# GpSimd scales a unit's probabilities in two instructions, one per arm, where it was one

## The edit

The one instruction that multiplies both arms of a unit (`p` is 128 x 2 x span) by the two reciprocals of each row becomes two, one for each arm (128 x span), with one reciprocal per row. The flag is raised by the second alone.

```diff
             def normalise(it, u):
                 pool.wait_ge(rec_ready.sem, rec_ready.at(it, u + 1))
                 p = probs(u)
-                pool.tensor_tensor(p, p, rec[:, u % 2].unsqueeze(2).to_broadcast([P, 2, span(u)]), ALU.mult)\
-                    .then_inc(normed.sem, 1)
+                for a in range(2):
+                    ins = pool.tensor_tensor(p[:, a], p[:, a], rec[:, u % 2, a:a + 1].to_broadcast([P, span(u)]), ALU.mult)
+                ins.then_inc(normed.sem, 1)
```

## The computation

```python
nq = rms(layernorm(x) @ w_cq);  q = [nq @ w_dq_nope, rope(nq @ w_dq_rope)]
a1 = softmax(causal(q @ k1.T * scale)) @ v1      # arm 0: latent keys
a3 = softmax(causal(q @ kw.T * scale)) @ vw      # arm 1: own keys of each head
a2 = softmax(q @ ks.T * scale) @ vs              # 32 selected tokens
x  = x + (g0 * a1 + g1 * a2 + g2 * a3) @ w_proj
x  = x + experts(layernorm(x))                   # 64 experts, routed by groups of sorted scores
```

## The kernel as it stood

| what | value |
|---|---|
| median of three runs | 2329.15 us |
| the profiled execution's own time | 2327.86 us |
| its span in the trace | 2326.1 us |
| TensorE matmul busy | 2154.2 us, 93% |
| TensorE weight load busy | 1477.6 us, 64% |
| VectorE busy | 1793.7 us, 77% |
| ScalarE busy | 1339.6 us, 58% |
| GpSimd busy | 1085.4 us, 47% |
| of that the multiplication by the reciprocals, into `prob` | 624.4 us, 480 instructions |
| mean granted TensorE clock | 0.98 of full speed |

### Its profile

One profiled execution on the slowest core, in us unless ns is written; L12 is line 12 of the kernel. 1 busy time (PEld: TensorE's weight loads), 2 busy tenths in 40 slices (PEclk: granted clock), 3 DMA queues, 4 the chain that ended last, 5 costly groups with the idle time before them and its releaser, 6 DMA issues.

```text
span 2326.1 us, 46903 instructions
## 1 busy us (share of the span) xinstructions
PE 2154.2 (93%) x15920; PEld 1477.6 (64%) x15920; DVE 1793.7 (77%) x3830; ACT 1339.6 (58%) x3489; POOL 1085.4 (47%) x873
## 2 busy tenths in 40 slices
PE   5799999999999999999999999999999979968999
PEld 3566666666666666666666666666666634423898
DVE  4467768886888688768877897799778749989565
ACT  2466666656665666566656666666666557835000
POOL 1355455544554455445444444444445547747200
PEclk9799999999999999999999999999999989989999
DMA  4000000000000000000000000000000063413775
GB/s 111 1 2 1 1 6 4 1 5 6 4 2 5 6 4 2 4 6 4 2 4 8 2 2 5 8 2 2 4 8 2 1 198 153 169 78 115 250 229 167
DMA packets 35157, 91.86 MB, mean 39 GB/s; under 512 B 6032, under 2 KB 11792, under 8 KB 34640
## 3 DMA queue, kind: packets, MB, share of 16 engines
q1 hardware_dynamic: 21456, 52.94, 7.4%
q10 hardware_dynamic: 13440, 35.66, 3.9%
HBM read 47.43 MB, written 39.58 MB: 37 GB/s over the span
## 4 chain that ended last, share of the span: by engine, by line
PE 38%; issue 22%; POOL 17%; DVE 16%; ACT 5%; DMA 1%; POOLq 0%; SPq 0%; ACTq 0%; DVEq 0%
POOL prob L461 12%; PE banks L983 7%; PE banks L1001 5%; PE banks L1348 4%; ACT prob L651 4%; PE banks L1019 3%; POOL qk L467 3%; PE banks L894 2%; PE banks L898 2%; DVE nmax L1518 2%; PE banks L905 1%; DVE parts L1874 1%; PE banks L1326 1%; DVE parts L1875 1%; DVE qT L1908 1%
## 5 line engine op out<-in xcount | busy, mean ns | idle before, releaser
L461 POOL TENSOR_TENSOR prob<-prob,rec 128x768 f32<-128x768 f32 (+3 forms) x480 | 624.4, 1302 | 575.9 <-DVE rec L1527 575.9
L651 ACT ACTIVATE prob<-banks,nmax 128x384 f32<-128x384 f32 (+3 forms) x960 | 507.2, 537 | 224.9 <-DVE nmax L1518 223.7
L1518 DVE TENSOR_REDUCE nmax<-banks 128x2 f32<-128x768 f32 (+3 forms) x512 | 417.8, 816 | 90.2 <-PE banks L983 87.8
L1001 PEld LDWEIGHTS banks<-cst,prob 128*128 128x128 f32 x2496 | 293.3, 142 | 193.2 <-issue 118.7
L1001 PE MATMUL banks<-cst,prob 128*128 128x128 f32 x2496 | 360.8, 277 | 27.5 <-POOL prob L461 25.5
L983 PE MATMUL banks<-k1T,qT 128*128 128x128 f32 (+3 forms) x1024 | 375.5, 449 | 0.0
L983 PE MATMUL banks<-k3T,qT 128*128 128x128 f32 (+3 forms) x1024 | 360.3, 434 | 0.0
L467 POOL TENSOR_TENSOR qk<-ra,rb 128x512 f32<-128x512 f32 x128 | 171.2, 1337 | 202.0 <-DVE rb L1403 202.0
L983 PEld LDWEIGHTS banks<-k3T,qT 128*128 128x128 f32 x1024 | 185.4, 191 | 101.6 <-issue 61.2
L1527 DVE RECIPROCAL rec<-den 128x2 f32<-128x2 f32 x512 | 81.2, 159 | 212.6 <-ACT prob L651 170.4
L651 ACT ACTIVATION_READ_ACCUMULATOR prob<-banks,nmax 128x1 f32 x960 | 195.2, 203 | 0.0
(11 more groups left out here) (282 smaller groups left out, 4074.6 us busy)
## 6 DMA issues: line engine op xcount, KB each, us to landing
hidden_dram<-v ACTq DMA_DIRECT2D x32, 512.0 KB, 2.6
hidden_dram<-pTo ACTq DMA_DIRECT2D x32, 512.0 KB, 2.6
qk<-hidden_dram SPq DMA_DIRECT2D x22, 512.0 KB, 3.9
k3T<-hidden_dram SPq DMA_DIRECT2D x22, 512.0 KB, 4.3
pTo<-hidden_dram SPq DMA_DIRECT2D x20, 512.0 KB, 3.6
x2dram<-attT SPq DMA_DIRECT2D x8, 256.0 KB, 2.0
wide<-in_w_up SPq DMA_DIRECT2D x1, 1024.0 KB, 4.8
wide<-in_w_gt SPq DMA_DIRECT2D x1, 1024.0 KB, 6.9
```

Source lines behind the costliest of these rows:

```text
L461: pool.tensor_tensor(p, p, rec[:, u % 2].unsqueeze(2).to_broadcast([P, 2, span(u)]), ALU.mult)\
L651: ins = act.activation(probs(u)[:, a], score_tiles(u)[:, a], ACT.Exp, bias=nmax[:, u % 2, a:a + 1], accum_out=den[:, u % 2, a:a + 1])
L1001: mm = pe.transpose(turn_tiles(u)[:, a, tile(kb)], probs(u)[:, a, tile(kb)], ident)
L1518: dve.tensor_reduce(nmax[:, u % 2], score_tiles(u), AX.X, ALU.max, negate=True).then_inc(maxed.sem, 1)
```

## On the chip

The edit hardly moved the run time (+0.49%).

The changed kernel takes 2339.85 us (median of six runs, 2337.63 to 2341.48) where the kernel before takes 2328.86 (six runs): 11.0 us more, a ratio of 1.0049 with a 95% interval of 1.0036 to 1.0062. It is slower by half a percent, clear of the spread of the runs.

What follows compares the result with a forecast made beforehand. The prediction took TensorE's fixed order of matmuls to set the pace, with GpSimd's scaling finished 0.15 us later per unit. Growing waits gave 5 to 14 us, of which it took 10, for 2339 us, range 2328 to 2355.

Steps and rivals of the forecast that it cites:

- The cost of a unit: GpSimd's scaling as two halves: fixed cost about 0.19 us, less 0.04 overlap, so 0.15 us more per unit.
- No gain in return: Splitting GpSimd's scaling wins nothing, since the flag still waits for the second arm.
- GpSimd's idle time holds the extra work: GpSimd, idle half the time, easily holds 77 us more work for 512 units.
- How many turns pay: TensorE's waits ended by the scaling, 34 matmul and 57 weight-load, grow 0.15 us each: 5 to 14 us, 10 taken.
- The upper bound: Scaling's 12% of the chain, about 280 us, is some 215 units; at 0.15 us each, 32 us.
- The way to the other side: GpSimd's two-dimensional form falls from 1.67 to 1.4 ns a column: kernel about 2322 us; chance of faster 0.11.

## Afterwards

### Why the prediction was right

The main cause of the loss: GpSimd's second instruction raises the flag of each unit (one head and 128 queries) later, by 0.15 us at 402 of 512 units and by more at the rest, and TensorE stands waiting for that flag about once in every group of 16 units, 33 of 34 times before the change at a wide unit (768 or 1024 columns), where the delay goes into the span: the waits at wide units grew by 9.0 us in all, where the two traces' spans differ by 9.4. With one scaling per unit as before, a tiny product of 128x1 elements put ahead of the flag gave the same loss (2340.3 us against 2329.9 before); the same product put behind the flag gave none (2329.95), though GpSimd was as busy.

- **The cost of a unit.** The prediction took the fixed cost of an instruction from the kernel before, 0.19 us as the difference between two halves and one whole, and took off 0.04 us, because an instruction starts that much before the record of the one ahead ends: 0.15 us. Measured: 2.04 us for a unit of 1024 columns that took 1.89, 1.18 for one of 512 that took 1.04. Right for 402 of the 512 units. At 110 the pair grew by more, up to 0.75 us, so that the mean is 0.21 and GpSimd's added work 106 us, not the 77 forecast. What the sum left out: a second instruction that begins while VectorE has one with two operands in SBUF under way ends only after it. With a tiny product of 128x1 elements as the second instruction this held at each of the 148 units at which it could be read (it then ended 0.05 to 0.07 us after VectorE's). The Trainium skill says in "GPSIMD Engine Reference", Instruction dispatch, that each of the engine's cores goes on to the next instruction as soon as it has done its share; the overlap of 0.04 us in the trace agrees with that.
- **No gain in return.** The prediction said that nothing is won as long as the flag waits for the second arm. That held, and its other half too: with a flag for each arm, so that TensorE turns the first arm while the second is scaled, the same GpSimd instructions took 2325.03 us against 2328.27, 0.17% faster than before the change.
- **GpSimd's idle time holds the extra work.** Right: the tiny product behind the flag cost nothing at 1209.6 us of busy time, where the kernel before had 1085.4.
- **How many turns pay.** The prediction counted the waits that the scaling had ended before (34 for matmuls, 57 for weight loads), let each grow by 0.15 us, and had 5 to 14 us; it expected some turns to become late and some slack to give back, and took 10. Measured: 11.0 us. The way was right and the size came out, but partly by luck: 10 was picked between two bounds, not added up. The 34 old matmul waits grew by 7.1 us, 0.21 each and not 0.15. In a middle batch four of them, one in each group, grew by 0.15, 0.25, 0.14 and 0.38 us, the longer two by as much as their pairs, which had to pass VectorE. And 26 waits are new, 8.2 us, all at units whose pair had grown by 0.28 us or more; 18 of them are at narrow units and cost nothing that could be measured, since with units 8 to 15 alone split, half of the instructions, the time was 2339.47 us, all of the loss.
- **The upper bound.** The scaling's share of the chain, about 280 us, gave 32 us for some 215 units. It wasn't nearly reached: between the two traces the distance grew at about ten of the 64 units of a batch. At most units of the chain, then, something else absorbs the delay; what it is there wasn't followed up.
- **The way to the other side**, a quicker rate per column in the plainer shape, didn't open: 512 columns in one row took 1050 ns, 512 in two rows 1039.

On the way one theory seemed to fall. The first kernels with a flag for each arm were slower than before the change (2337.86 us with all units, 2343.48 with three of sixteen), which speaks against the late flag as the cause. They had also changed the count of the flag from one to two per unit. That count alone, with the old scaling, costs 20 us (2348.51 against 2328.27), and it brings register instructions into VectorE's and TensorE's queues and a wait of its own onto GpSimd; without it the flag per arm is faster than before.

### What to carry to other kernels

Splitting an instruction costs its fixed part only where somebody stands waiting for the end: count the waits that it ends, multiply by the fixed part net of the overlap, and take the chain's share as an upper bound only. See also what VectorE has under way when the second instruction starts; here that, for the most part, brought the mean delay from 0.15 to 0.21 us. A split pays when the first half is handed on as it is finished; without a flag of its own it is a plain delay. Before judging such a handover, see whether the new flag's values need register arithmetic in a loop, and whether a wait has become an instruction of its own: give the first half a flag that counts as the others do.

### What the hardware showed

- An instruction of GpSimd with one element per partition, behind another, took 0.19 us at 332 of 512 units, as much as two halves of a scaling take longer than the whole, and delayed the flag by 0.15 us.
- While VectorE had an instruction with two operands in SBUF under way, such a GpSimd instruction didn't end: at 148 of 148 units it ended 0.05 to 0.07 us after VectorE's. Beside copies and reductions of PSUM alone it took 0.19 us at 151 of 151.
- Scaling with a repeated operand costs 1.67 ns per column, (1892 - 1039) / 512. The Trainium skill, "GPSIMD Engine Reference", Elementwise — side-by-side cycle accounting, gives 4497 ns for the addition of two full tensors at 2048 columns; 2.2 ns per column is an estimate from that page, and the trace's repeated operand is quicker. With two full operands of 512 columns (`qk` from `ra` and `rb`) the trace has 1337 ns on the mean, about what that estimate gives with 0.19 us added.
- A second wait for a flag already raised cost nothing at 512 turns (2329.35 us against 2328.73). But a flag that counts two where the others count one cost 20 us (2348.51 against 2328.27): the scaling began 0.065 us later after the reciprocal, and the reciprocal, where it waited for ScalarE's sums, 0.09 us later after these. Where GpSimd's part was absent, in two kernels with a flag for each arm, the count of two still cost some 14 us (2337.86 against 2325.03, each by its ratio to the kernel before).
